# VectorE builds the masked parts of three batches, and unit-matrix products fill TensorE's waits, at the start of the first narrow attention layer

**Profiler page.** One profiled execution on the slowest core, in us unless ns is written; L12 is line 12 of the kernel. 1 busy time (PEld: TensorE's weight loads), 2 busy tenths in 40 slices (PEclk: granted clock), 3 DMA queues, 4 the chain that ended last, 5 costly groups with the idle time before them and its releaser, 6 DMA issues. The chain is left out here.

```text
span 1681.2 us, 47955 instructions
## 1 busy us (share of the span) xinstructions
PE 1627.3 (97%) x16432; PEld 1351.8 (80%) x16432; DVE 1248.1 (74%) x2406; ACT 1176.6 (70%) x3648; POOL 712.9 (42%) x1045
## 2 busy tenths in 40 slices
PE   7999999999999999989989998988999999999997
PEld 6888888888888888879868887877888888888876
DVE  5777777777777777757647775655888888888884
ACT  4777777777777777753336665445888888888886
POOL 3444444454444444423244442633343434343440
PEclk9999999999999999999979999998999999999999
DMA  6777667788667776740000000014444444444440
GB/s 186 200 198 186 185 184 195 208 209 217 188 186 182 200 185 186 188 125 1 0 2 3 3 3 2 0 52 126 121 140 125 134 128 131 131 128 133 126 131 8
DMA packets 225245, 211.60 MB, mean 126 GB/s; under 512 B 19474, under 2 KB 222804, under 8 KB 225108
## 3 DMA queue, kind: packets, MB, share of 16 engines
q1 hardware_dynamic: 225108, 209.92, 45.3%
HBM read 109.72 MB, written 100.14 MB: 125 GB/s over the span
## 5 line engine op out<-in xcount | busy, mean ns | idle before, releaser
L907 POOL TENSOR_TENSOR L_probs<-L_probs,L_inv_sum 128x1024 f32<-128x1024 f32 x128 | 242.8, 1897 | 87.6 <-DVE L_inv_sum L803 87.6
L691 ACT ACTIVATE L_probs<-L_scores,L_neg_max 128x128 f32<-128x128 f32 x512 | 183.2, 387 | 133.9 <-DVE L_neg_max L783 133.9
L777 DVE TENSOR_REDUCE L_row_max<-L_scores 128x8 f32<-128x1024 f32 x128 | 156.1, 1220 | 41.6 <-PE L_scores L549 41.6
L2104 POOL TENSOR_TENSOR L2L_w_probs<-L2L_w_probs,L2L_w_inv_sum 128x1024 f32<-128x1024 f32 x64 | 121.4, 1897 | 125.0 <-DVE L2L_w_inv_sum L1907 124.8
L809 DVE STREAM_TRANSPOSE L_squares<-L_probs 128x1024 f32<-128x1024 f32 x125 | 152.9, 1224 | 0.3 <-POOL L_probs L907 0.3
L549 PE MATMUL L_scores<-L_kT,L_qT 64*128 64x128 f32 x2048 | 131.8, 278 | 0.9 <-ACT L_kT L680 0.9
L1175 DVE TENSOR_REDUCE L_maxima<-L_s_banks 128x4 f32<-128x512 f32 x128 | 87.7, 687 | 57.5 <-PE L_s_banks L1014 57.4
L600 PE MATMUL L_ring<-L_probsT,L_v 128*64 128x128 f32 x2048 | 126.6, 276 | 3.2 <-issue 1.3
L549 PEld LDWEIGHTS L_scores<-L_kT,L_qT 64*128 64x128 f32 x2048 | 119.4, 188 | 12.5 <-ACT L_oT L680 8.1
L600 PEld LDWEIGHTS L_ring<-L_probsT,L_v 128*64 128x64 f32 x2048 | 110.5, 137 | 23.2 <-issue 19.1
L793 DVE TENSOR_REDUCE L_sums<-L_probs 128x8 f32<-128x1024 f32 x64 | 78.1, 1220 | 65.2 <-ACT L_probs L698 65.2
(11 more groups left out here) (232 smaller groups left out, 4587.1 us busy)
## 6 DMA issues: line engine op xcount, KB each, us to landing
L_relay<-L_squares SPq DMA_DIRECT2D x125, 512.0 KB, 3.4
L_probsT<-L_relay SPq DMA_DIRECT2D x500, 128.0 KB, 3.6
L2L_relay<-L2L_w_squares SPq DMA_DIRECT2D x62, 512.0 KB, 3.2
L2L_w_probsT<-L2L_relay SPq DMA_DIRECT2D x248, 128.0 KB, 2.9
out_x<-x SPq DMA_DIRECT2D x32, 64.0 KB, 2.7
L0a_wq<-in_L_xattn_Wq SPq DMA_DIRECT2D x2, 256.0 KB, 3.0
L0a_wk<-in_L_xattn_Wk SPq DMA_DIRECT2D x2, 256.0 KB, 3.7
L0a_wv<-in_L_xattn_Wv SPq DMA_DIRECT2D x1, 512.0 KB, 6.4
```

The costliest lines, as they stand in the source:

```text
L691: done = nc.scalar.activation(slot_probs(at, 0)[:, n, :], scores[:, 0, r, i, :], ACT.Exp, scale=layer_of(at).scale, bias=neg_max[:, n:n + ...
L777: nc.vector.tensor_reduce(row_max[:, s, :], slot(s), AX.X, ALU.max).then_inc(max_ready[s], 1)
L907: nc.gpsimd.tensor_tensor(to, to, inv_sum[:, :, s, :].unsqueeze(3) .to_broadcast([TOKENS, 2, GROUP, TOKENS]), ALU.mult).then_inc(divided, 1)
L2104: nc.gpsimd.tensor_tensor(to, to, w_inv_sum[:, :, s, :].unsqueeze(3) .to_broadcast([TOKENS, 2, GROUP, TOKENS]), ALU.mult).then_inc(w_divid ...
```

**Starting point.**

| what | value |
|---|---|
| median of three runs | 1678.29 us (1677.02 to 1679.84) |
| the profiled execution, own time and span | 1682.89 us, span 1681.2 us |
| TensorE busy over the span | 1627.3 us (97%) |
| VectorE / ScalarE / GpSimd busy | 74% / 70% / 42% |
| granted TensorE clock, whole span | 0.982 |
| first instruction of `text_attention` on TensorE | 839.20 us |
| six masked parts of batch 0 on GpSimd | 1.74 us (four, keys), 0.89 us (two, queries) |
| VectorE, one 128x128 operation with masks (L1182) | 343 ns |
| VectorE, one maximum of 128x512 (L1175) | 687 ns |
| TensorE busy of 846 to 850 us, of 858 to 862 us | 2.40 of 4 us, 3.63 of 4 us |

**Reference program.**

```python
def _L1_xattn_ref(x, xf, Wq, bq, Wk, bk, Wv, bv, Wo, bo, ln_g, ln_b, W1, b1, W2, b2):
    ...
    q = (x @ Wq + bq).reshape(B, Tx, HEADS, HEAD_DIM).transpose(0, 2, 1, 3)
    k = (xf @ Wk + bk).reshape(B, Txf, HEADS, HEAD_DIM).transpose(0, 2, 1, 3)
    v = (xf @ Wv + bv).reshape(B, Txf, HEADS, HEAD_DIM).transpose(0, 2, 1, 3)
    scores = jnp.einsum('bhqd,bhkd->bhqk', q * SCALE, k)
    probs = jax.nn.softmax(scores, axis=-1)
    attn = jnp.einsum('bhqk,bhkd->bhqd', probs, v)
    out = attn.transpose(0, 2, 1, 3).reshape(B, Tx, D)
    out = out @ Wo + bo
    ...
```

**Modification.** In `text_attention`, VectorE makes the six masked parts of batches 0, 1 and 2 in steps -4, -3 and -2, behind its other work of the step; GpSimd makes those of batches 3 to 31 and holds its `q_part` of batch 3 back until the three are done. On TensorE, `keep_clock` multiplies the unit matrix into an unused score bank: two matmuls ahead of `turn` in steps -5 to -1, two ahead of `project` in steps -4 to -1, and three ahead of the first scores of batches 0 and 1, ahead of the wait in each case. These are 24 matmuls.

```diff
@@ text_attention
+    BY_DVE = 3
@@ scores_for_max
                 if h == 0:
                     if g == 0:
+                        if b < 2:
+                            keep_clock(nc, t_banks[:, T_BANKS - 1, 0, :], ident, 3)
                         pe.wait_ge(parts_ready, b + 1)
@@ turn
             def turn(t):
+                if t < 0:
+                    keep_clock(nc, t_banks[:, T_BANKS - 1, 0, :], ident, 2)
                 if nth_a["turn", t] > 1:
@@ block.vector
+            def set_first_parts(b):
+                dve.wait_ge(a_empty, nth_a["qkv", b - 4])
+                if b == 0:
+                    dve.wait_ge(masks_ready, 3)
+                for j in range(GROUP):
+                    other = (j + 2) % GROUP
+                    nc.vector.tensor_scalar(k_apart[:, b, j, :], qk[:, b % 2, 1, :], quad_mask[:, j:j + 1],
+                                            quad_mask[:, other:other + 1], ALU.mult, ALU.add)
+                for n in range(2):
+                    done = nc.vector.tensor_scalar(q_part[:, b, n, :], qk[:, b % 2, 0, :], half_mask[:, n:n + 1],
+                                                   half_bias[:, n:n + 1], ALU.mult, ALU.add)
+                done.then_inc(parts_ready, 1)
...
                 if real(t + 2):
                     find_maxima(t + 2, 3)
+                if 0 <= t + 4 < BY_DVE:
+                    set_first_parts(t + 4)
@@ block.gpsimd
+                if b == BY_DVE:
+                    pool.wait_ge(parts_ready, BY_DVE)
                 for n in range(2):
...
-            for b in range(BATCHES):
+            for b in range(BY_DVE, BATCHES):
                 set_parts(b)
```

**Effect.** New time over old: 0.9967, so close to no change.

Over 20 runs each, the changed kernel takes 1675.30 us (1670.26 to 1680.40) and the kernel before 1680.78 us (1675.54 to 1687.56). The ratio is 0.9967, 95% interval 0.9957 to 0.9977: 5.5 us faster, with 3.9 to 7.2 us in the interval. Over these 20 runs the changed kernel spent 27 us at half clock on average, worked out as twice (1 - granted clock) x span; over 23 runs the kernel before spent 51 us.

What follows compares the result with a forecast made beforehand. TensorE bounds nearly everywhere, but the fill is bound by the chain turn, copy, project, copy, masked parts, first scores. Gains of 0.3 + 1.2 + 2.5 = 4.0 us give 1674.3 us, 8 times in 10 between 1671.3 and 1678.8.

Steps and rivals of the forecast that it cites:

- The stretch that can be shortened: From about 844.9 to 865.3 us, TensorE at half its clock: these 20 us are all the change can shorten.
- First scores: Masked parts of batch 0 on VectorE save 0.7 to 1.6 us, unit products cost about 0.7 us; net 0.3 us.
- Steps -2 and -1: 846.82 to 860.94 us: 14.1 us fall to 10 at full clock, plus 1.1 and 0.5 us of costs; gain 2.5 us.
- Step 0: Took 6.25 us mostly at half clock, against step 1's 5.04 us at full: gain 1.2 us.
- Sum: Over the fill and step 0, 0.3 + 1.2 + 2.5 = 4.0 us, nothing given back later: 1674.3 us.
- The strongest way to slower: In the fill, clock falls anyway, unit products and VectorE's parts delay the chain: about 3 us more, 1681.5 us; slower 0.06.

**Why the prediction was right, and which terms were off.**

**Main cause.** The layer is shorter because unit-matrix products in TensorE's waits keep its clock at full for most of the time in which the layer's pipeline fills. (Of the layer's 40 steps, -5 to 34, the fill is taken here up to the first scores of step 2.) The half-clock stretch fell from 20.5 us to 3.4 us in the two traces, and the fill from 33.03 to 29.33 us. With the layer run eight times over, the whole change was 4.5 us shorter on average (34.20 to 29.7 us), the unit products alone 4.9 us (29.3 us), and VectorE's masked parts alone 1.0 us longer (35.17 us). So the layer accounts for 3.7 to 4.5 us of the 5.5 us measured; 4.5 us lies inside the measurement's interval (3.9 to 7.2 us), 3.7 us just under it. The timings by themselves do not show this: with the unit products alone the whole kernel took 0.9969 of the time before, with VectorE's parts alone 0.9970, the latter by a gain outside the layer.

**The stretch that can be shortened** was named rightly: the fill and step 0, at half clock from about 844.8 to 865.3 us. Step 1, behind it, takes 5.04 us before and after. The Trainium skill, page "TensorE: Matmul & The Clock Gate", section "What's actually happening", says that the array's clock is gated according to how busy TensorE has been. The traces agree for this fall: TensorE was busy 1.12 of the 2 us ahead of it before, and 1.97 of 2 us at the same place after, with the clock up. They do not show what sets the later one: the changed kernel's clock fell in step -1 behind 2 us with 1.88 busy.

**First scores, forecast 0.3 us sooner net:** measured 0.34 us (7.62 to 7.28 us). Its two parts were about right as well. VectorE made the six parts in 1.63 us (forecast 1.2 to 2.1), and its parts without unit products brought the first scores 0.95 us sooner (forecast 0.7 to 1.6); the unit products took back 0.61 us (forecast 0.7), 0.46 us of it before the last part was done.

**Steps -2 and -1, forecast 2.5 us:** measured 1.75 us (14.12 to 12.37 us). This term was too large, although the forecast delay of a maximum by batch 2's parts was there (a wait of 0.52 us, forecast 0.5). The clock fell once more, for 3.4 us in the middle of step -1, which the estimate for a full clock left out. With batch 2's parts left to GpSimd, at full clock throughout, the same two steps took 10.71 us, a gain of 3.4 us.

**Step 0, forecast 1.2 us:** measured 1.61 us (6.25 to 4.64 us). The forecast took the next step's 5.04 us as its full-clock time, but step 0 has no weighing of an earlier batch to do.

**Sum, forecast 4.0 us:** 3.7 us in the layer, 5.5 us in the timing. That the sum comes so near the layer's 3.7 us is in part luck: one term was 0.75 us too large and another 0.4 us too small. That the timed kernel, at 1675.30 us, comes near the forecast 1674.3 us is in part luck too: the forecast counted from a median of three runs, 1678.29 us, and 20 runs gave 1680.78 us. Nothing was given back later, as forecast, but the wider claim that this fill is all that the change can shorten was too firm. In the traces the unchanged code behind the fill took 799 to 809 us, and longer when more of it was at half clock (6 to 34 us). The two traces compared here differ by 4.1 us there.

**The strongest way to slower** (the clock falls all the same, the unit products stand in the chain, VectorE's parts hold up its maxima) did not come. The clock did fall in every passage of the whole change, but for 3.4 or 6.8 us only. With VectorE's parts alone, at half clock, the parts held up nothing in steps -2 and -1: these took 6.85 and 7.27 us, as in the kernel before. Step 2 came later there because the clock came back later, after 24 to 27 us at half.

**What stays open.** VectorE's parts alone were timed at 0.9970 (0.9954 to 0.9986) although they make the layer no shorter. In their trace the gain was behind the layer, 9.9 us with 27 us less at half clock there, and over their 12 runs the whole kernel spent 38 us at half clock against 51 us for the kernel before. Why a change in this layer should lower the half clock in the later ones is not explained. A delay of 2.2 us put ahead of the last layers, in the kernel before, did not bring it: 1.0020 (1.0001 to 1.0038), with 50 us at half clock. The whole change spent 27 us at half clock over its 20 runs, 24 us less than the kernel before; its fill accounts for 17 us of these by the eight passages (mean 4.7 against 21.8 us), so some 7 us less fell elsewhere. At the 9.9 us for 27 us of the traces that is 2 to 3 us, an estimate. It is not shown how much of the whole change's 5.5 us came this way.

**What to carry to other kernels.**

Where TensorE works through a chain of short waits, look at the granted clock of that stretch first: filling the waits with harmless matmuls was worth 4 to 5 us here, while making a link of the chain 1 us faster gave nothing up to step 2 as long as the clock stayed down. With the clock held, two batches' parts on VectorE were worth 0.57 us (23.20 to 22.63 us to step 1, one trace each). Put the filler ahead of the wait, as far into the fill as the waits go: without the late unit products the clock was at half for 10.2 us instead of 3.4 us. Keep other work off the engine that the next link needs: leaving batch 2's parts to GpSimd brought step 1 1.66 us sooner, in one trace whose clock also stayed up. Judge such a change by several passages through the stretch, since the half clock of one passage differs from that of the next.

**What the runs showed of the hardware.**

- The same fill, in the same kernel, got 17.1, 20.5 or 23.9 us at half clock in eight passages of one execution. The length of a half-clock stretch is not fixed by the code alone.
- A faster link did not shorten the half clock: with VectorE's parts and no unit products it lasted 27.3 us in the single trace and in seven of eight passages (23.9 us in the other), against 17.1 to 23.9 us with the slower GpSimd. The seven passages came out alike and count for little more than one; whether the faster link made it longer is not shown.
- The clock fell without any long pause: in the kernel before, TensorE's waits from 838.4 us to the fall at 844.8 us were 0.4 to 0.8 us each, and it was busy 1.12 of the last 2 us. The Trainium skill, page "TensorE: Matmul & The Clock Gate", section "HAM oscillation — how this bites in real kernels", puts the fall down to long idle gaps; here it came with several short ones, and the measurement decides.
- In one execution (the layer eight times with the whole change) the full level was 0.95 instead of 1.00, from 16 us on. The Trainium skill, page "TensorE: Matmul & The Clock Gate", section "What's actually happening", has two states, half rate and full; its section "Seeing it yourself" adds 13/16 once three cores of a die run dense matmuls. This kernel runs on one core and its trace shows 0.95, and the measurement decides.
